# Attention scores in three half banks, maxima in three banks, and one denominator sum moved from GpSimd to TensorE

### Which function is being tuned?

```python
def _L0_attn_ref(x, Wq, Wkv_down, Wk_up, Wv_up, Wo):
    ...
    q = (x @ Wq.T).reshape(b, t, N_HEADS, HEAD_DIM)
    kv_latent = x @ Wkv_down.T
    k = (kv_latent @ Wk_up.T).reshape(b, t, N_HEADS, HEAD_DIM)
    v = (kv_latent @ Wv_up.T).reshape(b, t, N_HEADS, HEAD_DIM)
    scale = HEAD_DIM ** (-0.5)
    scores = jnp.einsum('bqhd,bkhd->bhqk', q, k) * scale
    attn = jax.nn.softmax(scores, axis=-1)
    out = jnp.einsum('bhqk,bkhd->bqhd', attn, v)
    ...
x = x + _L0_attn_ref(_layernorm(x, axis=-1), ...)
```

### What was edited?

`p_s` becomes three tiles of one bank (512 columns) each, used in the order of `SCORE_BANKS`; each score half is counted by itself, and each exponential of 1024 columns becomes two of 512. `p_m` becomes three banks in the order of `MAX_BANKS`, a ring of 17 places in each head (16 halves and the transposition of the maxima); `max_bank_read` waits for the last reader of the bank. GpSimd makes five additions in place of six, so that `denominators` multiplies two tiles of `probs` by ones beside `sum_p`.

```diff
-POOL_SUMS = (1, 2, 3, 4, 5, 6)
+SCORES = 2 * KT
+RING = SCORES + 1
+SCORE_BANKS = tuple(i % 3 for i in range(SLOTS * SCORES - 4)) + (0, 1, 0, 2)
+MAX_BANKS = tuple(i % 3 for i in range(SLOTS * RING))
+def last_use(banks, i):
+    return next(d for d in range(1, len(banks)) if banks[i - d] == banks[i])
+POOL_SUMS = (1, 2, 3, 4, 5)
...
-        p_s = [ctx.enter_context(nc.psum_tensor(f"p_s{i}", [P, T], F32)) for i in range(2)]
-        p_m = [ctx.enter_context(nc.psum_tensor(f"p_m{i}", [P, HALF], F32)) for i in range(2)]
+        p_s = [ctx.enter_context(nc.psum_tensor(f"p_s{i}", [P, HALF], F32)) for i in range(3)]
+        p_m = [ctx.enter_context(nc.psum_tensor(f"p_m{i}", [P, HALF], F32)) for i in range(3)]
...
-                        pool.wait_ge(probs_d, u * KT + k + 1)
+                        pool.wait_ge(probs_d, u * SCORES + 2 * k + 2)
...
+        def max_bank_read(pe, u, place):
+            at = place % RING - last_use(MAX_BANKS, place)
+            ago, at = (1, at + RING) if at < 0 else (0, at)
+            first = isinstance(u, int) and u == ago - 1
+            if at == TURN:
+                if not (first or (isinstance(u, int) and u == ago)):
+                    pe.wait_ge(max_parts, ONE + u - ago)
+            elif not first:
+                pe.wait_ge(max_read, (u - ago) * SCORES + (at if at < TURN else at - 1) + 1)
...
         def max_half(pe, r, s, n):
...
-            if n == TURN:
-                pe.wait_ge(max_read, u * 2 * KT + TURN)
-            elif n == TURN + 1 and not first:
-                pe.wait_ge(max_parts, ONE + u)
-            elif n > TURN or not first:
-                pe.wait_ge(max_read, u * 2 * KT + n - 1)
+            max_bank_read(pe, u, max_place(s, n))
...
         def score(pe, r, s, k, h):
...
-            g = u * KT + k
-            if h == 0 and not (isinstance(g, int) and g < 2):
-                pe.wait_ge(probs_d, g - 1)
+            read = u * SCORES + 2 * k + h - last_use(SCORE_BANKS, s * SCORES + 2 * k + h) + 1
+            if not (isinstance(read, int) and read <= 0):
+                pe.wait_ge(probs_d, read)
             cols, q = slice(k * P, (k + 1) * P), slice(h * HALF, (h + 1) * HALF)
-            mm = nc.tensor.matmul(p_s[k % 2][:, q], ka[s][:, cols], qa[s][:, q], start=True, stop=True)
-            if h == 1:
-                mm.then_inc(scores, 1)
+            nc.tensor.matmul(score_bank(s, k, h)[:, :], ka[s][:, cols], qa[s][:, q], start=True, stop=True).then_inc(scores, 1)
...
-                        act.wait_ge(scores, u * KT + k + 1)
                         act.wait_ge(pv_d, PV0 + (u - 1) * KT + k + 1)
...
-                        nc.scalar.activation(probs[k][:, :], p_s[k % 2][:, :], ACT.Exp, scale=ESCALE[:, 0:1]).then_inc(probs_d, 1)
+                        for h in range(2):
+                            act.wait_ge(scores, u * SCORES + 2 * k + h + 1)
+                            nc.scalar.activation(probs[k][:, h * HALF:(h + 1) * HALF], score_bank(s, k, h)[:, :], ACT.Exp,
+                                                 scale=ESCALE[:, 0:1]).then_inc(probs_d, 1)
```

More of the change, by code:

```diff
@@ L513, in _, with max_place, turn_place, turn_bank @@
                                                 probs[k][:, :], ALU.add).then_inc(sum_p_d, 1)
+        def max_place(s, n):
+            return s * RING + (n if n < TURN else n + 1)
         def max_bank(s, n):
-            return p_m[(s + n + (n >= TURN)) % 2]
+            return p_m[MAX_BANKS[max_place(s, n)]]
+        def turn_place(s):
+            return (s + 1) % SLOTS * RING + TURN
+        def turn_bank(s):
+            return p_m[MAX_BANKS[turn_place(s)]]
+        def max_bank_read(pe, u, place):
[7 more added lines that the diff above has]
+                pe.wait_ge(max_read, (u - ago) * SCORES + (at if at < TURN else at - 1) + 1)
         def max_half(pe, r, s, n):
             u = r * SLOTS + s
-            first = isinstance(u, int) and u == 0
             if n == 0:
                 pe.wait_ge(operands_in[s], (r + 1) * LOADS * 16)
-            if n == TURN:
-                pe.wait_ge(max_read, u * 2 * KT + TURN)
-            elif n == TURN + 1 and not first:
-                pe.wait_ge(max_parts, ONE + u)
-            elif n > TURN or not first:
-                pe.wait_ge(max_read, u * 2 * KT + n - 1)
+            max_bank_read(pe, u, max_place(s, n))
             nc.tensor.matmul(max_bank(s, n)[:, :], qa[s][0:KA, (n // 2) * P:(n // 2 + 1) * P],
@@ L537, in max_turn, with score_bank @@
             pe.wait_ge(max_row, u + 1)
-            if exists(r, s, 1):
-                pe.wait_ge(max_read, (u + 1) * 2 * KT + TURN - 1)
+            max_bank_read(pe, u + 1, turn_place(s))
             nc.tensor.transpose(turn_bank(s)[0:KT, 0:P], rowmax[:, :], c["ident"][:, :]).then_inc(max_T, 1)
-        def turn_bank(s):
-            return p_m[(s + 1 + TURN) % 2]
+        def score_bank(s, k, h):
+            return p_s[SCORE_BANKS[s * SCORES + 2 * k + h]]
         def score(pe, r, s, k, h):
@@ L567, in values @@
             u = r * SLOTS + s
-            pe.wait_ge(probs_d, u * KT + k + 1)
+            pe.wait_ge(probs_d, u * SCORES + 2 * k + 2)
             if k == 0:
```

### What does the profiler show before the change?

The page is one execution under the profiler, slowest core; times in us unless marked ns, Lnnn a source line. Parts: engine busy times, 40 slices in busy tenths (PEclk is TensorE's granted clock), DMA queues, the critical chain, the costliest instruction groups (busy, mean ns, idle before and its releaser), DMA issues. The chain is left out here.

```text
span 2414.4 us, 46210 instructions
## 1 busy us (share of the span) xinstructions
PE 1787.0 (74%) x11537; PEld 945.5 (39%) x11537; DVE 1615.0 (67%) x4305; ACT 1122.1 (46%) x1761; POOL 1619.5 (67%) x1152
## 2 busy tenths in 40 slices
PE   7979998998898889888555349947767777200797
PEld 3423333333333333333345348833444444100697
DVE  5757888888888888886355444418888888550353
ACT  4626555565656556656344325522444444212243
POOL 0018999999999999999355543358888875226465
PEclk9969999999999999999666569969899989555899
DMA  5733111111111111110222233330000000122232
GB/s 164 241 122 110 44 44 44 43 43 43 44 44 42 41 41 42 44 44 27 68 81 75 75 103 126 126 133 20 20 21 20 17 17 9 40 72 94 84 103 67
DMA packets 136151, 159.19 MB, mean 66 GB/s; under 512 B 25722, under 2 KB 102529, under 8 KB 136097
## 3 DMA queue, kind: packets, MB, share of 16 engines
q1 hardware_dynamic: 120832, 128.12, 17.4%
q0 software_dynamic: 13824, 29.43, 3.9%
q10 hardware_dynamic: 1440, 1.06, 0.1%
HBM read 85.31 MB, written 73.71 MB: 66 GB/s over the span
## 5 line engine op out<-in xcount | busy, mean ns | idle before, releaser
L512 POOL TENSOR_TENSOR sum_p<-sum_p,probs 128x1024 f32<-128x1024 f32 x320 | 754.3, 2357 | 25.6 <-ACT probs L639 0.6
L644 DVE TENSOR_REDUCE halfmax<-p_m 128x1 f32<-128x512 f32 x1024 | 645.0, 676 | 186.6 <-PE p_m L531 185.3
L639 ACT ACTIVATE probs<-p_s,ESCALE 128x1024 f32<-128x1024 f32 x512 | 567.9, 1114 | 373.5 <-PE p_s L555 366.7
L531 PE MATMUL p_m<-ka,qa 96*128 96x512 f16 x1024 | 402.8, 394 | 100.6 <-DVE halfmax L644 72.4
L555 PE MATMUL p_s<-qa,ka 98*128 98x512 f16 x1024 | 392.0, 386 | 4.1 <-ACT probs L639 2.6
L562 PE MATMUL p_o<-probs,vh 128*32 128x256 f32 x4096 | 275.0, 386 | 0.4 <-ACT probs L639 0.4
L531 PEld LDWEIGHTS p_m<-ka,qa 96*128 96x128 f16 x1024 | 99.1, 97 | 373.5 <-DVE halfmax L644 313.4
L1535 PE MATMUL ln_p_cum<-ln_kv,c_tri 128*128 128x512 f32 (+1 forms) x384 | 173.3, 595 | 72.4 <-POOL ln_kv L1479 72.4
L1109 POOL DMA_INDIRECT xs<-r_xn,r_slot x128 | 126.0, 985 | 127.2 <-DVE r_slot L1068 88.0
L512 POOL TENSOR_TENSOR sum_p<-probs 128x1024 f32<-128x1024 f32 x64 | 150.1, 2346 | 80.2 <-ACT probs L639 80.2
L1193 ACT ACTIVATE e_h<-e_p_h,e_w 128x256 f32<-128x256 f32 x316 | 126.4, 474 | 160.2 <-PE e_p_h L1172 90.7
(11 more groups left out here) (299 smaller groups left out, 2769.9 us busy)
## 6 DMA issues: line engine op xcount, KB each, us to landing
e_xb<-xs SPq DMA_DIRECT2D x40, 257.0 KB
e_xb<-xs SPq DMA_DIRECT2D x78, 128.0 KB, 2.0
ys<-e_y SPq DMA_DIRECT2D x78, 128.0 KB, 1.9
v<-pj_v SPq DMA_DIRECT2D x8, 1024.0 KB, 5.0
qa<-q SPq DMA_DIRECT2D x64, 128.0 KB, 2.6
ka<-k SPq DMA_DIRECT2D x64, 128.0 KB, 2.6
vh<-v SPq DMA_DIRECT2D x64, 128.0 KB, 2.1
o<-ot SPq DMA_DIRECT2D x256, 32.0 KB, 1.5
```

Source lines behind the costliest of these rows:

```text
L512: nc.gpsimd.tensor_tensor(sum_p[s % 2][:, :], (sum_p[s % 2] if n else probs[0])[:, :], probs[k][:, :], ALU.add).then_inc(sum_p_d, 1)
L531: nc.tensor.matmul(max_bank(s, n)[:, :], qa[s][0:KA, (n // 2) * P:(n // 2 + 1) * P], ka[s][0:KA, (n % 2) * HALF:(n % 2 + 1) * HALF], start ...
L639: nc.scalar.activation(probs[k][:, :], p_s[k % 2][:, :], ACT.Exp, scale=ESCALE[:, 0:1]).then_inc(probs_d, 1)
L644: nc.vector.reduce_max(halfmax[s % 2][:, n % 2, n // 2:n // 2 + 1], max_bank(s, n)[:, :], AX.X).then_inc(max_read, 1)
```

### How fast was the old version?

| what | before |
|---|---|
| median time of 3 runs | 2411.72 us |
| profiled execution | 2416.12 us |
| its span | 2414.4 us |
| TensorE matmul, busy | 1787.0 us (74%) |
| VectorE, busy | 1615.0 us (67%) |
| ScalarE, busy | 1122.1 us (46%) |
| GpSimd, busy | 1619.5 us (67%) |

### Faster or slower?

The kernel now needs 3.9% more time.

The kernel became slower: 2507.53 us in place of 2415.62 us (medians of ten runs each), a ratio of 1.0386 with a 95% interval from 1.0365 to 1.0406. The profiled execution has a span of 2500.9 us.

What follows compares the result with a forecast made beforehand. It took TensorE and VectorE alternating over two maxima banks to bound a head. VectorE's 12.5 us plus 1.3 us idle make 13.8 us; saving 1.5 us over some 62 heads, 93 us, turns 2411.7 into 2319 us (2270 to 2400).

Steps and rivals of the forecast that it cites:

- VectorE's 12.5 us and about 1.3 us of remaining idle time: Attention, per head: VectorE's work plus the idle time left with a third maxima bank make 13.8 us, from 15.3.
- The attention runs at full clock: Attention: the forecast's starting claim, with no engine full; of 200 us VectorE works 163.8 and GpSimd 184.3 us.
- the 1.4 to 1.5 us that were forecast: Attention heads: VectorE's 2.7 us idle falls to about 1.3 us; 1.5 us over some 62 heads is 93 us.
- four pauses a head: Attention, while TensorE multiplies values and denominators: a third bank holds one more half, about 0.63 us, through each pause.
- the pause at the denominators: Longest VectorE pause of a head: only partly removed; denominators grow by about 0.6 us a head, partly hidden.
- GpSimd's 14.1 us a head: Attention: losing one addition of 2.36 us lowers GpSimd's floor to about 11.8 us, so it cannot hold the head back.
- The exponentials fit: ScalarE, per head: 16 exponentials at an estimated 0.65 us make 10.4 us instead of 8.9, within its waits for scores.
- The way to the other side that was named: TensorE's stream stops at each group's fourth half, some 0.2 us each; about 50 us lost, 2462 us; slower: chance 0.11.

### Why was the prediction wrong?

It forecast 2319 us (2270 to 2400), faster; the kernel took 2507.53 us, 3.9% slower.

**The main cause.** A small instruction that the change doesn't touch became thirteen times as long. VectorE's maximum of two operands in SBUF (128 x 8 numbers, once a head) took 0.167 us before, because in most heads it began 0.2 us or more ahead of GpSimd's first addition, with GpSimd idle; in the changed kernel it begins 0.24 us behind that addition and takes 2.13 us, ending when the addition ends. TensorE's transposition of the maxima, in the middle of an in-order stream, waits for it, and in three heads of four TensorE's clock is at its lower level afterwards. Put in a form with one operand, at the same 0.24 us, the row maximum takes 0.171 us, and the kernel 2333.07 us, 3.3% faster than before the change. With its two operands kept and GpSimd's addition held back until it is done, it takes 0.168 us, and the kernel 2341.66 us, 3.4% faster than its own runs of before. In the kernel before, the one-operand form changed nothing (1.0015 of before).

The Trainium skill, "SBUF — State Buffer", section "Who interferes with whom", says that a VectorE instruction with two SBUF inputs contends with a GpSimd instruction that reads SBUF, and that whichever comes second blocks until the first has finished. The traces agree: 2.13 us behind the addition, 0.17 us ahead of it, 0.17 us with one input behind it. Whether GpSimd would block behind VectorE no run here shows.

**The step that failed** is the claim that taking VectorE's pauses away leaves "VectorE's 12.5 us and about 1.3 us of remaining idle time" a head. The busy time was carried over from the trace as if it could not change. In the changed kernel VectorE's work is 14.2 us a head, of which the row maximum is 2.13, and its idle time 2.8 us (131.1 us in 47 heads); with the one-operand form they are 12.3 and 1.8 us. The kernel before already held a hint: the row maximum had a median of 167 ns and a longest of 453 ns, on operands of one size. In 15 of 64 heads it lasted 0.42 to 0.45 us; the one at 316.05 us lasted 0.43 us, to 316.48, and met the end of a chain of additions that began at 304.35 us and lasted 12.10 us, to 316.45.

**The clock.** "The attention runs at full clock" was also carried over. TensorE stands still for 1.31 us for the row maximum, and in three heads of four its clock falls afterwards from 2.4 to 1.2 GHz, which makes the values and the denominators last longer (16 products with the values take 1.94 us in place of 1.07): the next pause of VectorE is 3.1 to 3.3 us in place of 1.62 us. Heads with the full clock take 15.89 us, the others 17.4 to 17.6 us. Of the 2.88 us a head between the changed kernel and the one with the one-operand row maximum, 1.70 us come from the wait and 1.18 us with the clock. The Trainium skill, "TensorE: Matmul & The Clock Gate", Part 1, says that the clock follows how busy TensorE has lately been; here it falls behind the idle time and stays at 1.00 in the run without it.

**What was right, and by how much.**
- The third maxima bank takes 1.4 us a head off VectorE's idle time (3.2 us with two banks, 1.8 with three, both with the rest of the change and the one-operand form), as much as the 1.4 to 1.5 us that were forecast. (The forecast counted four pauses a head; the trace of before has three, 157 in 52 heads.) Going from two banks to three brought 98 us there, 1.56 us a head. The idle time left (89.2 us in 700 us of the trace, 49.4 heads) is more than the 1.3 us that were forecast: the pause at the denominators is 1.63 us, as long as the 1.61 us of before. With two banks and the rest of the change it is 2.05 us, so the third bank takes 0.42 us from it and the rest of the change had added 0.44 us; the added product stands right there and is the likely reason, but no run separates it.
- The head was forecast at 13.8 us, and is 14.18 us with the one-operand row maximum; the kernel at 2319 us, and is then 2333 us. That agreement belongs to a kernel with one instruction more changed, not to the one that was forecast.
- That GpSimd's 14.1 us a head had to come down was right: with six additions, three banks and the one-operand row maximum GpSimd works 194.6 of 200 us and a head takes 14.48 us.
- The exponentials fit, at 0.687 us each where 0.65 was estimated; ScalarE still waits for scores.

**The way to the other side that was named** (three score halves stop TensorE, 2462 us) was not the one. All three score banks are in the run that is 3.3% faster than before, and there the score halves find TensorE idle for 4.2 us in 800 us of the trace: a weight load that waits some 0.3 us for an exponential (77.2 us in 238 times) hides behind the matmul under way. The direction was missed by leaving out a coupling of two engines that no semaphore shows.

**What stays open.** Which part of the change moved the row maximum behind the addition was not isolated. The third bank is not it: with two banks, halved exponentials and five additions the row maximum also begins 0.23 to 0.24 us behind the addition in three heads of four. The addition that was taken away has a part in it: with six additions, three banks and the one-operand form the row maximum begins 3.5 us ahead of the head's first addition, though GpSimd is then still adding for the head before. The exponentials in halves, for whose second half of a tile GpSimd waits, are a likely part too, but no run separates them from the three score banks. How long a two-operand row maximum takes with six additions was not measured.

### What carries over to other kernels?

When a change shifts the phase of engines, look for VectorE instructions that read two operands from SBUF while GpSimd reads SBUF: their wait is not shown as a wait, but as a longer instruction, so compare the shortest, median and longest duration of the small ones. Where such an instruction stands in a chain that TensorE waits for, give it a form with one SBUF operand, or order GpSimd behind it. And when a well-founded gain turns into a loss, first compare the durations of the instructions that the diff does not touch: here one row of 64 instructions pointed to it, and two runs confirmed it.

### What did the runs show of the hardware?

A maximum of two SBUF operands of 128 x 8 numbers takes 0.167 us by itself and 2.13 us when it begins 0.24 us into a GpSimd addition of 2.35 us; a reduction of the same 16 numbers per partition takes 0.171 us in the same place. An instruction of VectorE that reads one operand from PSUM and one from SBUF does not show it: the second part of the split maxima (`max_lo`) takes 0.28 us at 701.55 us of the changed kernel, in the middle of two additions that last from 700.18 to 704.99 us, and 0.28 us in each of the 64 heads. An idle time of 1.31 us of TensorE, once in a head of some 17 us, was followed by the half clock in three heads of four, in a stable pattern of four heads (17.58, 17.44, 17.35 and 15.89 us); the fourth has the same idle time and keeps the full clock, and why is not shown.
